# Own query side made as two products with the landmarks as weights and turned back, and one key-score product ahead of the last column sums

### Which function is being tuned?

```python
q_l = q.reshape(b, HEADS, M, l, DIM_HEAD).mean(3)
k_l = k.reshape(b, HEADS, M, l, DIM_HEAD).mean(3)
sim1 = jnp.einsum('bhid,bhjd->bhij', q, k_l)
sim2 = jnp.einsum('bhid,bhjd->bhij', q_l, k_l)
sim3 = jnp.einsum('bhid,bhjd->bhij', q_l, k)
attn1, attn2, attn3 = softmax(sim1), softmax(sim2), softmax(sim3)   # over the last axis
attn2_inv = moore_penrose_pinv(attn2)      # start: attn2.T / (max column sum * max row sum), over all batches and heads
out = attn1 @ attn2_inv @ (attn3 @ v)
```

### What was edited?

The own query side is made in one place by two products: the landmarks are the weights (64 columns), one product for the even heads and one for the odd heads, each with four heads' `g_q` as 512 moving columns, and each fills one half of bank 4's rows. The result has landmarks in rows, so ScalarE copies it out to `b_tok` (a part of `e3`'s room), four transposes turn it, two heads each, into bank 4 again, and ScalarE copies `b_own` out as before. The transposes stand where the second four heads' products stood. `keys_scores(1, 6)` moves ahead of `column_sums(2)` and `column_sums(3)`.

```diff
+        b_tok = e3[:, 0:2, :].rearrange("p a t -> p (a t)")[:, 0:HM]
...
-                eng.wait_ge(s["b_mm"], 2)
+                eng.wait_ge(s["b_mm"], 1)
...
-            def own_keys(hds):
-                for hd in hds:
-                    mm = pe.matmul(bank[4][:, cols(hd, M)], g_q[:, hd % 2 * PAIRS + hd // 2, :], landmarks[:, 0, :],
-                                   start=True, stop=True)
-                mm.then_inc(s["b_mm"], 1)
 
             pe.wait_ge(s["a_evac_a"], 3)
-            own_keys(range(4))
+            for q in range(2):
+                mm = pe.matmul(bank[4][half(q), :], landmarks[:, 0, :], g_q[:, q * PAIRS:(q + 1) * PAIRS, :],
+                               start=True, stop=True)
+            mm.then_inc(s["b_mm"], 1)
...
             heads_product(bank[5], x, lambda r, p: ident[r, r], "xt_mm")
-            own_keys(range(4, HEADS))
+            pe.wait_ge(s["b_evac"], 1)
+            for p in range(PAIRS):
+                t = pe.transpose(bank[4][:, cols(p)], b_tok[:, cols(p)], ident)
+            t.then_inc(s["b_mm"], 1)
...
-            pe.wait_ge(s["b_evac"], 1)
+            pe.wait_ge(s["b_evac"], 2)
             keys_scores(0, 5)
             pe.wait_ge(s["x1_evac"], 1)
             pe.wait_ge(s["sub2"], 2)
             heads_product(bank[0][:, 0:PM], pS[0], lambda r, p: pS[0][r, p, :], "s2_mm")
+            keys_scores(1, 6)
             column_sums(2)
             column_sums(3)
-            keys_scores(1, 6)
...
             exponentials2_summed(1, 3)
+            act.wait_ge(s["b_mm"], 1)
+            act.activation(b_tok, bank[4][:], ACT.Copy).then_inc(s["b_evac"], 1)
             act.wait_ge(s["xt_mm"], 1)
```

### What does the profiler show before the change?

The page is one execution under the profiler, slowest core; times in us unless marked ns, Lnnn a source line. Parts: engine busy times, 40 slices in busy tenths (PEclk is TensorE's granted clock), DMA queues, the critical chain, the costliest instruction groups (busy, mean ns, idle before and its releaser), DMA issues.

```text
span 158.5 us, 3762 instructions; the slowest of 8 cores (157.1 to 158.5 us)
## 1 busy us (share of the span) xinstructions
PE 149.7 (94%) x1268; PEld 113.4 (72%) x1268; DVE 124.3 (78%) x412; ACT 117.4 (74%) x358; POOL 75.1 (47%) x84
## 2 busy tenths in 40 slices
PE   7987989999999989999999899999999999999993
PEld 3356956757666757888888688887777877777871
DVE  0068998798999868764447899998999897999880
ACT  3167978768679786854289999888888878887770
POOL 4004920046010222216000049999699985988960
PEclk9999999999999999999999999999999999999999
DMA  5899999999999999999991000000000000000000
GB/s 119 183 307 298 242 287 308 333 343 310 333 227 215 215 215 213 215 213 217 215 203 23 0 4 2 0 2 6 0 0 0 0 16 0 2 4 2 0 16 16
DMA packets 4312, 21.02 MB, mean 133 GB/s; under 512 B 466, under 2 KB 1605, under 8 KB 2117
## 3 DMA queue, kind: packets, MB, share of 16 engines
q0 software_dynamic: 2304, 16.78, 43.0%
q1 hardware_dynamic: 1845, 3.94, 9.6%
q10 hardware_dynamic: 144, 0.07, 0.2%
HBM read 20.59 MB, written 0.19 MB: 131 GB/s over the span
## 4 chain that ended last, share of the span: by engine, by line
PE 60%; POOL 10%; ACT 9%; DVE 8%; issue 4%; DMA 4%; POOLq 1%; SPq 1%; ACTq 0%; DVEq 0%
POOL acc L1112 10%; PE bank L681 9%; PE bank L683 9%; PE bank L682 9%; PE bank L445 6%; PE bank L390 5%; DMA win<-win_in 4%; PE bank L307 3%; PE bank L363 2%; PE bank L627 2%; PE bank L381 2%; PE bank L454 1%; ACT v_lo L838 1%; PE bank L497 1%; PE bank L508 1%
## 5 line engine op out<-in xcount | busy, mean ns | idle before, releaser
L1112 POOL TENSOR_TENSOR acc<-acc,zring 126x512 f32<-126x512 f32 x41 | 53.9, 1330 | 24.6 <-ACT zring L1011 22.2
L1011 ACT ACTIVATE zring<-bank,fa 126x128 f32<-126x128 f32 x168 | 47.5, 394 | 8.6 <-PE bank L683 8.4
L1479 DVE SCALAR_TENSOR_TENSOR acc<-bank,fa,acc 126x128 f32<-126x128 f32 x182 | 49.2, 339 | 2.9 <-PE bank L683 2.7
L681 PE MATMUL bank<-v_hi,xhi 128*126 128x512 f32 x95 | 38.1, 401 | 0.5 <-DVE acc L1476 0.5
L683 PE MATMUL bank<-v_hi,xlo 128*126 128x512 f32 x95 | 37.7, 396 | 0.0
L682 PE MATMUL bank<-v_lo,xhi 128*126 128x512 f32 x95 | 37.5, 394 | 0.0
L681 PEld LDWEIGHTS bank<-v_hi,xhi 128*126 128x126 f32 x95 | 17.7, 187 | 5.0 <-issue 0.9
L683 PEld LDWEIGHTS bank<-v_hi,xlo 128*126 128x126 f32 x95 | 17.7, 186 | 4.3
L682 PEld LDWEIGHTS bank<-v_lo,xhi 128*126 128x126 f32 x95 | 17.8, 187 | 4.2
L1073 POOL DMA_DIRECT2D v_lo<-vw x8 | 7.1, 1008 | 21.8 <-ACT v_lo L838 21.8
L838 ACT ACTIVATE v_lo<-v_hi 128x512 fp32r<-128x512 f32 x22 | 12.8, 629 | 0.1
(11 more groups left out here) (227 smaller groups left out, 268.4 us busy)
## 6 DMA issues: line engine op xcount, KB each, us to landing
v_hi<-vw POOLq DMA_DIRECT2D x8, 1024.0 KB, 18.2
v_lo<-vw POOLq DMA_DIRECT2D x8, 1024.0 KB, 19.2
pack_c<-pack_c_in SPq DMA_DIRECT2D x1, 1152.0 KB, 11.6
win<-win_in SPq DMA_DIRECT2D x3, 371.0 KB, 7.4
wqkt<-wqkt_in SPq DMA_DIRECT2D x1, 512.0 KB, 9.3
win<-win_in SPq DMA_DIRECT2D x2, 185.5 KB, 3.4
rows<-rows_in SPq DMA_DIRECT2D x1, 192.0 KB, 12.2
pack_b<-pack_b_in SPq DMA_DIRECT2D x1, 190.5 KB, 9.6
```

Source lines behind the costliest of these rows:

```text
L681: pe.matmul(to[R, :], xhi[:, i, :], v_hi[:, cols(c, GRP), :], start=True, stop=False)
L1011: ins = act.activation(to, product_bank(i, c)[R, cols(j)], ACT.Copy, scale=fa[R, i, GRP * c + j:GRP * c + j + 1])
L1112: pool.tensor_tensor(to, to, zring[R, n % ZR, :], ALU.add).then_inc(s["accp"], 1)
L1479: dve.scalar_tensor_tensor(to, prod, w, to, ALU.mult, ALU.add).then_inc(s["acc_step"], 1)
```

### How fast was the old version?

| what | value |
|---|---|
| time, median of 2 runs | 160.4 us (160.36 to 160.44) |
| profiled execution, its own time | 160.28 us |
| its span, slowest core | 158.5 us (cores 157.1 to 158.5) |
| PE busy | 149.7 us (94%), 1268 instructions |
| DVE busy | 124.3 us (78%), 412 instructions |
| ACT busy | 117.4 us (74%), 358 instructions |
| POOL busy | 75.1 us (47%), 84 instructions |
| granted PE clock | 9 tenths or more of full speed in all 40 slices |

### What happened to the run time?

The kernel needs nearly the same time, 0.31% more.

The changed kernel takes 160.93 us (median of 43 runs) against 160.37 us before (42 runs); the ratio is 1.0031 with a 95% interval of 1.0019 to 1.0043, so it is slower by 0.30 to 0.69 us. Runs in which one die was disturbed are left out of every ratio, mean and spread here.

A forecast was written before the change was run, and what follows sets the result against it. The prediction took VectorE's chain, not TensorE, to bound the kernel at the change. Earlier square and added copy counted nothing, later column sums at worst 0.1 us, a sum of 0 to -0.1 us: 160.3 us, range 159.8 to 160.8.

The forecast's parts named there:

- That TensorE does not set the pace at the change, that VectorE's chain does, and that a shorter stretch there reaches nothing: From 39.3 to 47.2 us VectorE sets the pace; the square comes up to half a microsecond earlier, without effect at the end.
- That the new copy fits into ScalarE's gap: The added copy costs ScalarE about 0.60 us, within the 1.29 us in which it waits for the turned x.
- That the column sums behind the second key scores end in time for VectorE: Column sums end by 47.84 instead of 47.27 us; VectorE comes at 47.75, so at worst 0.1 us is lost.
- That the four transposes cost no more than the eight instructions that they replace: Between the turned x and its square, four transposes take at most the time of the eight instructions they replace.
- The sum, 0 to -0.1 us: Whole kernel: nothing gained at the end, at worst 0.1 us lost at VectorE's reduction of the column sums.
- The strongest way to the other side, column sums that come late (160.8 us): Column sums later by, say, 0.91 us of key scores move their maximum and the inverse's start by 0.4 us; no separate chance.

The follow-up runs named there:

- e3t: Not a run but a name in the code: its first product with `vb` starts the stretch, 8.61 to 9.03 us before and 8.32 to 9.33 us after.

### Why was the prediction wrong?

It said 160.3 us (159.8 to 160.8), no change or 0.1 us less; measured were 160.93 us, and 0.30 to 0.69 us more.

*That TensorE does not set the pace at the change, that VectorE's chain does, and that a shorter stretch there reaches nothing:* right. The square of x started 0.38 us earlier (43.42 less the shift of 0.24, against 43.56), ScalarE copied it out no earlier, and every core of both kernels took 8.49 us from the last copy of landmark keys to the maximum over the column sums, and 10.87 us from there to the second query scores, within 0.02 us.

*That the new copy fits into ScalarE's gap:* right. It took 0.65 us and left 0.79 us of waiting. With the copy alone added to the kernel before, the time was 1.0013 of before (0.9984 to 1.0043) and the slowest core stood 0.77 us above the mean, as before (0.78 to 0.85).

*That the column sums behind the second key scores end in time for VectorE:* right; 47.89 us against 48.00.

*That the four transposes cost no more than the eight instructions that they replace:* right as a time (0.66 against 1.10 us). The two products with the landmarks as weights took 1.08 us where the first four of before took 1.00.

*The sum, 0 to -0.1 us:* this step failed. It counted durations and waits between 39 and 48 us and put everything behind at nothing, TensorE's saved instructions with it, without a reason. They had an effect 30 us later. TensorE's instructions come in blocks of 16 KB by a DMA queue of its own (10 packets of 16,384 bytes for 2600 records of TensorE), beside 1 MB loads of values that keep the DMA engines full (5.27 MB between 55 and 80 us). The change takes 16 instructions out of TensorE's queue, so that each later block has to be there at another point of the work.

The wait for one of these blocks, in the last steps of the pseudo-inverse, stands in both kernels behind 1722 records of TensorE (its weight loads, products and semaphore instructions in the trace), and in the changed kernel that is eight products further on. The load of this block comes late in both kernels, but not by the same spread: 3.00 to 4.14 us after record 1466 (256 ahead of the wait) in the 24 cores profiled with the old number of instructions, and 2.27 to 4.65 us after it in the 32 cores with 16 fewer and full loads. With the 1 MB loads cut it starts within 0.3 us of that record. At the wait for it every one of the 24 cores loses 0.28 to 1.04 us, while of the 32 cores 14 lose nothing and 18 lose 0.06 to 1.56 us. One block earlier a difference was seen whose part in this was not tested: in the kernel before, record 1210 starts 0.16 us before GpSimd has finished issuing a 1 MB load, in the changed kernel 0.07 us after, and the next load of TensorE's instructions starts 3.2 to 5.5 us after that record instead of mostly 1.7 to 2.8. From the first product of `e3t` with `vb` to the first of `pY` with `uw`, some cores of the changed kernel then lose nothing (8.32 us, where before none was under 8.61), others take up to 9.87 us, where before none was over 9.03. With both kernels on one chip the mean of the cores moved by -0.05 us, and the slowest core, which is the time, stood 1.14 us above it instead of 0.85.

The main cause is this wider spread of the cores through late blocks of TensorE's instructions. What shows it: over the timed runs the slowest core stood 1.14 to 1.27 us above the mean of the eight in all four series with 16 instructions fewer and full loads, also where four of the own-key products were only left out of the kernel before, and 0.77 to 0.85 us in all with the old number, also with all of the change's work and four unused products put back (0.82 us; the time, 1.0006 of before with 0.9965 to 1.0048, is too wide to tell by itself). With each of eight 1 MB loads cut to 64 KB, the changed kernel had 8.32 us in every core, 0.84 us of spread and 0.9973 of the time before (0.9954 to 0.9992). An estimate from the profiles agrees in size: if each of eight cores draws its arrival at the first product of `e3t` with `vb` from the 56 cores profiled with full loads, and the time from there to the first of `pY` with `uw` from the 24 cores with the old number of instructions or the 16 of the changed kernel, the slowest is 0.39 us later with the latter; 0.50 us was measured. The spread itself, 1.16 us in the runs of the changed kernel against 0.77 to 0.85, is 0.31 to 0.39 us of it. What the rest is stays open: the runs of the kernel before that gave the 160.37 us have no span by core.

*The strongest way to the other side, column sums that come late (160.8 us):* the direction came true, the mechanism did not: the column sums ended 0.11 us before VectorE came to them, so that 160.8 lies near the measured 160.93 us is chance. Its price was not that of its condition either: column sums that end 0.91 us after 47.84 would move their maximum from 47.75 by 1.0 us, and 0.4 is what 0.91 us after 47.27 gives.

The Trainium skill, page "Runtime: NRT & Kernel Launch", section "Instruction fetch mechanics", says that instructions come in blocks of 16 KiB, 256 instructions, that the sequencer fetches the next block on its own DMA queue while it executes the present one, and that the cost of crossing from one block to the next is "mostly hidden". The traces agree with the size (16,384 bytes a packet, waits 256 records apart) and, with the bulk loads cut, with the time of the request for the block that matters here (within 0.3 us of the start of the block ahead). Beside the bulk loads the cost was not hidden: TensorE stood idle for up to 1.29 us in a core.

What stays open. With 16 fewer instructions, 7 of 16 cores of the changed kernel were long, and 2 of 16 without its transposes and order; so few cores don't tell whether these raise the share. In the two kernels with products left out (without and with the copy) the mean of the cores fell by 0.30 and 0.16 us, which is why they came out at 1.0010 and 1.0018 and not at 1.003. That TensorE's record comes after the issue of the 1 MB load rather than before its end goes with the late load of instructions in all 56 profiled cores with full loads but for two (both 0.16 us ahead, with lags of 4.04 and 4.30 us); but it changed together with the number of instructions, and the 1 MB load itself was not moved in an experiment. Why cores of one execution differ was not found.

### What carries over to other kernels?

In a program of thousands of unrolled instructions, count them as well as their time: 16 instructions fewer moved a wait to another place, 30 us behind the edit, where it was nothing in some cores and 1.3 us in others, and four unused products, put where TensorE waits anyway, brought the old place and the old spread back. Where "issue" stands in front of a product on the chain of waits while large loads run, look whether it stands behind the same number of instructions in both kernels. And where the slowest of several cores is the time, compare the stage core by core: a change that leaves the mean where it was (-0.05 us on one chip) can still cost.

### What did the runs show of the hardware that was not expected?

A 16 KB load of instructions whose packet takes about 0.9 us started 2.3 to 4.7 us after the record one block ahead while a queue of 1 MB loads kept 16 DMA engines full, and at that record (-0.29 to 0.05 us) without them. Whether TensorE's record came 0.16 us before or 0.07 us after the end of another engine's issue of a load went with a difference of 1.7 us in when the next load of its instructions started (2.4 us after the record in the mean of 24 cores, 4.1 us in the mean of 32); the number of instructions changed with it, so the order alone is not shown as the cause.
